# A graph layer and expert layer kernel: general branch moved behind the main pass, first six tiles fed from SBUF, W shifted on ScalarE, edge rows staged at another pace

**Trace summary.** How to read it: one execution, slowest core, us unless ns; L and a number is a source line. 1 busy time by engine, 2 the same in 40 slices (tenths; PEclk the granted TensorE clock), 3 DMA queues, 4 the chain that set the end, 5 groups by cost and what they waited for, 6 DMA issues and landing times.

```text
span 732.1 us, 14661 instructions
## 1 busy us (share of the span) xinstructions
PE 648.0 (89%) x3668; PEld 554.9 (76%) x3669; DVE 590.4 (81%) x1916; ACT 348.6 (48%) x702; POOL 407.7 (56%) x935
## 2 busy tenths in 40 slices
PE   4834668888888988888999999999999999999986
PEld 4612566777777777777888888888888888888875
DVE  8774588898898898898888888888887888888763
ACT  2234445554544445454554555555555555555441
POOL 1435976666666666665555554555555555555541
PEclk9977689999999999999999999999999999999999
DMA  7342335444344444443243333324233333322011
GB/s 183 102 135 73 116 92 170 145 142 131 126 138 140 134 125 144 140 132 115 87 121 95 115 101 102 114 86 128 87 115 101 105 111 93 122 86 88 29 44 45
DMA packets 45411, 81.59 MB, mean 111 GB/s; under 512 B 10215, under 2 KB 10344, under 8 KB 45380
## 3 DMA queue, kind: packets, MB, share of 16 engines
q1 hardware_dynamic: 43620, 75.49, 33.3%
q0 software_dynamic: 1760, 5.77, 3.0%
HBM read 49.93 MB, written 31.31 MB: 111 GB/s over the span
## 4 chain that ended last, share of the span: by engine, by line
PE 68%; DVE 17%; issue 7%; POOL 5%; DMA 2%; ACT 1%; DVEq 0%; ACTq 0%; POOLq 0%
PE bank L875 55%; PE bank L869 3%; PE bank L900 3%; DVE st L1048 2%; PE bank L860 2%; PE bank L917 2%; DVE split L1190 1%; DVE g_scale L1100 1%; DMA xg<-in_x_dram,csrc 1%; POOL g_rstd L518 1%; DVE g_stats L1061 1%; POOL rstd L525 1%; DVE g_shift L1102 1%; PE bank L918 1%; DVE both L1012 1%
## 5 line engine op out<-in xcount | busy, mean ns | idle before, releaser
L875 PE MATMUL bank<-wH,split 128*128 128x512 f32 x632 | 214.2, 400 | 0.0
L875 PE MATMUL bank<-w1H,split 128*128 128x296 f32 x632 | 146.9, 306 | 7.1 <-DVE split L1195 7.1
L875 PEld LDWEIGHTS bank<-wH,split 128*128 128x128 f32 x632 | 120.9, 191 | 25.8
L875 PE MATMUL bank<-wL,split 128*128 128x512 f32 x316 | 127.2, 403 | 0.0
L875 PEld LDWEIGHTS bank<-w1H,split 128*128 128x128 f32 x632 | 111.1, 196 | 11.7 <-issue 7.9
L585 POOL TENSOR_TENSOR both<-both,xr 128x512 f32<-128x512 f32 x79 | 101.2, 1281 | 3.3 <-ACT both L725 1.8
L699 ACT ACTIVATE ex<-top 128x1 f32<-128x1 f32 x79 | 23.3, 295 | 160.9 <-DVE top L1213 160.9
L725 ACT ACTIVATE both<-bank,dis 128x512 f32<-128x512 f32 x79 | 54.5, 690 | 93.5 <-PE bank L875 93.5
L732 ACT ACTIVATE w_nat<-both,shift,rstd 128x512 f32<-128x512 f32 x79 | 64.5, 816 | 67.1 <-DVE shift L1164 67.1
L875 PE MATMUL bank<-w2H,hH 128*128 128x512 f32 x158 | 64.9, 411 | 33.5 <-issue 17.0
L525 POOL TENSOR_TENSOR rstd<-ve,half 128x1 f32<-128x1 f32 x158 | 87.0, 551 | 12.4
(11 more groups left out here) (172 smaller groups left out, 1477.2 us busy)
## 6 DMA issues: line engine op xcount, KB each, us to landing
win<-edge_rows SPq DMA_DIRECT2D x79, 258.0 KB, 2.8
xr<-in_x_dram SPq DMA_DIRECT2D x78, 256.0 KB, 2.8
out_dram<-both SPq DMA_DIRECT2D x78, 256.0 KB, 2.1
edge_rows<-staged SPq DMA_DIRECT2D x20, 516.0 KB, 2.9
w_nat<-in_L_gnn_W_dram SPq DMA_DIRECT2D x1, 1024.0 KB, 7.3
w_nat<-in_L_ffn_W_dram SPq DMA_DIRECT2D x4, 128.0 KB
w_nat<-in_L_ffn_W_dram SPq DMA_DIRECT2D x1, 512.0 KB
edge_rows<-staged SPq DMA_DIRECT2D x1, 258.0 KB, 5.0
```

The costliest lines, as they stand in the source:

```text
L875: last = mm(out, l, r, start=(i == 0), stop=(i == len(groups) - 1))
```

**Starting point.**

| what | value |
|---|---|
| median of 3 runs | 734.64 us |
| the profiled execution | 734.2 us |
| its span in the trace | 732.1 us |
| TensorE matmul busy | 648.0 us (89%) |
| VectorE busy | 590.4 us (81%) |
| GpSimd busy | 407.7 us (56%) |
| ScalarE busy | 348.6 us (48%) |
| mean granted clock of TensorE | 0.963 of full speed |
| chain that ended last | TensorE 68%, VectorE 17%, issue 7%, GpSimd 5% |

**Computes.**

```python
# x: [10000, 512], src, dst: [12500]
def graph(x, src, dst, W, b):                    # x already layer-normed
    deg = segment_sum(ones, src_with_loops)
    dis = rsqrt(deg)
    h = x @ W.T + b
    return relu(segment_sum((dis[src] * dis[dst])[:, None] * h[src], dst))
def experts(x, Wg, bg, W1, b1, W2, b2, Ws1, bs1, Ws2, bs2):   # x already layer-normed
    weights, selected = top_k(x @ Wg + bg, 2)
    comb = scatter(softmax(weights), selected)   # [10000, 8]
    h = relu(einsum('sd,edf->sef', x, W1) + b1)
    y = einsum('sef,efd->sed', h, W2) + b2
    return einsum('se,sed->sd', comb, y) + 0.5 * (relu(x @ Ws1 + bs1) @ Ws2 + bs2)
x = x + graph(layernorm(x), src, dst, W, b)
out = x + experts(layernorm(x), ...)
```

**Patch.** The general program is no longer a second copy of the pipeline. The short pipeline always runs; where a tile is crowded, each engine runs a serial pass over all tiles behind it that overwrites the output. The flag is loaded after step 5 (step 11 on the DMA queue). Tiles 0 to 5 take their edges by four matmuls from the first two blocks, which are also kept in SBUF (`first_rows`), and no longer from windows in device memory. W is shifted by row in its natural layout on ScalarE and then transposed a second time on TensorE; before, GpSimd subtracted a mean row from the turned W. Of the lookup of `dis` for the edges (`dis_of_rows`), one of five groups stays ahead of the pipeline by need, the others go into steps 0 to 3, and the counts of edges into steps 0 to 2. Blocks 2 to 4 are staged in steps 1, 2 and 4, and from step 6 on one in every second step, up to step 35. The shift of W1 moves from step 0 ahead of the pipeline. There are 4 warm-up matmuls where there were 14.

```diff
-LEAD = 5
-WARM_UP = 14
-STAGED = (K - LEAD) // 3
+WARM_UP = 4
+LEAD = 2
+OWN = 6
+STAGE_AT = {1: 2, 2: 3, 4: 4}
+PREPARE_AT = {0: 2, 1: 3, 3: 4, 5: 5}
+GATHER_AT = {2: 5, 4: 6}
+LOW_AT = {2: 2, 3: 3, 5: 4}
...
-            for c in range(DC):
-                pool.wait_ge(s_meanc, 1)
-                nc.gpsimd.tensor_tensor(w_nat[:, c, :], w_turned[:, c, :], v_mean[:], ALU.subtract).then_inc(s_wv, 1)
...
+            for o in range(DC):
+                nc.scalar.activation(w_nat[:, o, :], w_nat[:, o, :], ACT.Identity, bias=row_shift[:, o:o + 1]).then_inc(s_wv, 1)
...
+            pe.wait_ge(s_wv, DC)
+            for c in W_ORDER:
+                for o in range(DC):
+                    last = pe.transpose(bank[4 + c][:, o * P:(o + 1) * P], w_nat[:, o, c * P:(c + 1) * P], ident)
+                last.then_inc(s_wt2, 1)
...
+                if t.known() and t.c < OWN:
+                    pe.wait_ge(s_first, FIRST)
+                    for k in range(FIRST):
+                        for h in range(2):
+                            last = mm(pS[:], hot_own[:, t.c % 2, k, :], first_rows[:, k, h, 0:D], start=(k == h == 0),
+                                      stop=(k == FIRST - 1 and h == 1))
+                    last.then_inc(s_sum, 1)
                 else:
-                    pe.wait_ge(s_hotw, t.number(1))
                     mm(pS[:], hot[:, t.c % 3, :], win[:, t.c % 3, 0:D], start=True, stop=True).then_inc(s_sum, 1)
...
-            pe.wait_ge(s_rows, 1)
-            flag = pe.value_load(crowded[0:1, 0:1], min_val=0, max_val=1)
-            with pe.If(flag > 0):
-                program(True)
-            with pe.Else():
-                program(False)
+            def load_flag():
+                flags.append(pe.value_load(crowded[0:1, 0:1], min_val=0, max_val=1))
+
+            steps(pe, step, RING, T + S_F2, after_known=load_flag)
...
+            with pe.If(flags[0] > 0):
...
+                general_tiles(pe, general)
...
             def step(s, staging):      # VectorE
...
+                if rows:
+                    edge_scale(rows)
+                if prepared and not early:
+                    edge_stats(prepared)
...
+                if s.known() and s.c < RING:
...
+                    if s.c + 1 < K // J4:
+                        dis_of_rows(s.c + 1)
+                    if s.c == 2:
+                        counts()
...
-                    if prepares(s, staging):
-                        edge_scale(staged_in(s).plus(1))
```

More of the change, by code:

```diff
@@ L320, in rows_of, with in_step, staged_in, prepared_in @@
             return Rows(s.regs, s.c // 2 + c)
-        def staged_in(s):
+        def in_step(s, staging, table, even, ahead):
             if s.known() and s.c < RING:
[L325 to L334, removed]
+                return Rows(None, table[s.c]) if s.c in table else None
+            return rows_of(s, ahead) if staging == ALL and s.c % 2 == even else None
+        def staged_in(s, staging):
+            return in_step(s, staging, STAGE_AT, 0, LEAD)
+        def prepared_in(s, staging):
+            return in_step(s, staging, PREPARE_AT, 1, LEAD + 1)
+        def gathered_in(s, staging):
+            return in_step(s, staging, GATHER_AT, 0, LEAD + 2)
+        def lowered_in(s, staging):
+            return in_step(s, staging, LOW_AT, 1, LEAD)
         def registers(eng, i):
             return eng.snap(i * RING), eng.snap(i * 16), eng.snap(i * 32), eng.snap(i * 3)
-        def steps(eng, body, first, last, ahead=1, stage_until=None, between=None):
+        def steps(eng, body, first, last, ahead=1, staged=(0, 0), after_known=None):
             start, stop = first // RING, first // RING + (T - ahead - first) // RING
-            middle = start if stage_until is None else stage_until
-            staging = stage_until is not None
             for s in range(first):
-                body(Tile(None, s), staging)
-            for a, b in ((start, middle), (middle, stop)):
+                body(Tile(None, s), ALL)
+            if after_known is not None:
+                after_known()
+            full, part = max(staged[0], start), max(staged[0] + staged[1], start)
+            for a, b, staging in ((start, full, ALL), (full, part, PART), (part, stop, NONE)):
                 if b > a:
@@ L352, in steps, with general_tiles @@
                         for u in range(RING):
-                            body(Tile(regs, u), staging and a == start)
-                if b == middle and between is not None:
-                    between()
+                            body(Tile(regs, u), staging)
             for s in range(stop * RING, last):
[L357 to L366, removed]
+                body(Tile(None, s), NONE)
+        def general_tiles(eng, body):
+            with eng.Fori(0, T - 1) as i:
+                body((eng.snap(i * 1), eng.snap(i * 16), eng.snap(i * GEN_WINDOWS), eng.snap(i * GEN_WINDOWS * 16), eng.snap(i * G_DVE), eng.snap(i * G_POOL), eng.snap(i * G_PE)), P)
+            t = T - 1
+            body((t, t * 16, t * GEN_WINDOWS, t * GEN_WINDOWS * 16, t * G_DVE, t * G_POOL, t * G_PE), LAST)
         block = ctx.enter_context(nc.Block())
@@ L405, in _ @@
                 sp.dma_start(w2_nat[r + FE + NE:r + G3, 2, :], bs2.rearrange("(a d) -> a d", a=1)).then_inc(s_w2, 16)
[L407 to L414, removed]
+            for t in range(4, RING):
                 load_x(Tile(None, t))
@@ L443, in store @@
                 sp.dma_start(out[bass.ds(t.number() * P, n), :], ob[0:n, t.c % 3, :]).then_inc(s_out[t.c % 3], 16)
[L445 to L470, removed]
@@ L472, in _, with all_stored, step @@
-            flag = sp.value_load(crowded[0:1, 0:1], min_val=0, max_val=1)
-            with sp.If(flag > 0):
-                program(True)
-            with sp.Else():
-                program(False)
-            for i in range(3):
-                sp.wait_ge(s_out[i], 16 * len(range(i, T, 3)))
+            def all_stored():
+                for i in range(3):
+                    sp.wait_ge(s_out[i], 16 * len(range(i, T, 3)))
+            def step(s, staging):
+                known = s.known() and s.c < 2 * RING
+                if s.exists() and s.at_least(RING):
+                    load_x(s)
+                if known and s.c < FIRST:
+                    store_rows(Rows(None, s.c))
+                if known and s.c == OWN:
+                    store_rows(Rows(None, 2))
+                    sp.wait_ge(s_pad_st, 16)
+                    sp.wait_ge(s_fkeys, 16 * FIRST)
+                    sp.wait_ge(s_rows, 1)
+                if s.exists() and s.at_least(OWN):
+                    needed = []
+                    if known and s.c == OWN:
+                        needed = [Rows(None, k) for k in range(3)]
+                    elif staging != NONE and s.c % 2 == 0:
+                        needed = [rows_of(s, -1)]
+                    load_window(s, needed)
+                if known and s.c >= OWN and s.c % 2 == 1:
+                    store_rows(rows_of(s, 0))
+                elif not known and s.c % 2 == 1 and (staging == ALL or staging == PART and s.c < 4):
+                    store_rows(rows_of(s, 0))
+                if s.back(STORE_LAG).exists():
+                    store(s.back(STORE_LAG))
@@ new lines, in _, with general @@
+            flags = []
+            def load_flag():
+                flags.append(sp.value_load(crowded[0:1, 0:1], min_val=0, max_val=1))
+            steps(sp, step, 2 * RING, T + STORE_LAG, staged=(6, 1), after_known=load_flag)
+            def general(at, n):
+                t, t16, tw, tw16, tdve, tpool, tpe = at
+                sp.dma_start(xr[0:n, 0, :], x[bass.ds(t * P, n), :]).then_inc(s_gx, 16)
+                with sp.Fori(0, GEN_WINDOWS) as w:
+                    sp.wait_ge(s_gused, w + (tw + 1))
+                    sp.dma_start(win[:, 0, :].bitcast(F32), edge_rows[bass.ds(w * 2 * WIN, 2 * WIN), :]).then_inc(s_gwin, 16)
+                sp.wait_ge(s_gdve, tdve + G_DVE)
+                sp.dma_start(out[bass.ds(t * P, n), :], ob[0:n, 0, :]).then_inc(s_gout, 16)
@@ L481, in _ @@
+            with sp.If(flags[0] > 0):
+                all_stored()
+                general_tiles(sp, general)
+                sp.wait_ge(s_gout, 16 * T)
+            all_stored()
         @block.gpsimd
@@ L617, in step @@
                         third_group()
-            def general_rows(k):
-                indices(k.plus(2), FIRST + 5)
-                edge_rsqrt(k.plus(1))
-                gather(k.plus(2))
-                edge_low(k)
-            pool.wait_ge(s_rows, 1)
-            flag = pool.value_load(crowded[0:1, 0:1], min_val=0, max_val=1)
-            with pool.If(flag > 0):
-                edge_rsqrt(Rows(None, FIRST))
-                all_rows(pool, general_rows)
-                steps(pool, step, RING, T + S_GATE, ahead=2)
@@ L672, in edge_high @@
             def edge_high(k):
-                if not k.known() or k.c >= 3:
+                if k.known() and k.c < 5:
```

(180 more changed lines are left out.)

592 lines of the change are left out of this document (316 added, 276 removed).

**Estimate beforehand.** Bounds: waits between engines in the prologue and first six steps, VectorE and what it waits for in staging steps, TensorE afterwards. Terms -14 - 6 + 9 + 1 = -10 us gave about 724 us, range 715 to 732.

**After the run.** New time over old: 0.9444, so faster.

| | before | after |
|---|---|---|
| median | 734.63 us (4 runs, 732.84 to 735.1) | 693.66 us (4 runs, 692.01 to 694.45) |
| ratio | | 0.9444, 95% interval 0.9419 to 0.9468 |
| the profiled execution, its span | 734.2 us, 732.1 us | 694.16 us, 692.3 us |

The account below looks back on a forecast made before the run.

Parts of the forecast that it names:

- third term of the sum: Staging steps: staging runs to step 35, not 29; six more steps at 1.5 us more, 9 us lost.
- first six steps: Steps of about 10 us: W1 shift and gather waits leave the chain, against some 6 us added; net about 6 us saved.
- prologue: Ahead of the first steps: TensorE's turn of tile 0 moves from 57.02 to about 43 us, 14 us saved.
- The flag's 3.51 us: Prologue, ahead of the turn of tile 0: the flag costs VectorE 3.51 us of issue.
- The 1 us set aside: At the loop's door: loading the flag there may cost 1 us.
- The other side: Lookups, counts and four-matmul sums lengthen first six steps by about 10 us, blocks wait for stores: 738 us; slower: 0.08.

**Why the prediction was wrong.**

The direction was right, the size was not: 724 us in 715 to 732 us was forecast, 693.66 us was measured. The step that failed is the third term of the sum, the price of a staging step, that is a step in which a block of edge rows is prepared. The prediction read 8.9 us for a step with staging and 7.4 us without it, took the 1.5 us between them as fixed, charged six more such steps with 9 us, and put the 24 steps in which both kernels stage at no change. These 24 steps became 16.4 us shorter, and the six cost 0.8 us. The change itself took about half of the price away: a staging step fell from 8.9 to 8.2 us (24 steps in 213.17 and 196.78 us), and a step without staging stayed at 7.5 us (42 steps in 315.00 and 314.68 us).

**The main cause.** In the kernel before, VectorE computed the scale and the shift of a staged block at the end of the odd step. There it waited 0.57 us for GpSimd's root, and then both operations, which handle one number per partition, ran until GpSimd's addition and subtraction of 512 columns ended: 1.11 and 1.36 us instead of about 0.2 us. VectorE set the pace of these steps, and TensorE waited for it: from 120 to 320 us the chain that ended last held 56.1 us of VectorE, and after the change none. The diff moves the two to the head of the next step. That move alone, made in the kernel before, took it from 734.58 to 715.85 us; the move alone undone in the kernel after took it from 693.66 to 714.97 us. So some 19 to 21 of the 41 us hang on it. Nearly all of the rest lies in the earlier start of tile 0 (11.1 us between the two traces) and in the first six steps (11.45 us). That two tensor inputs are what makes VectorE wait was shown at the old place: with one tensor input each, and the other operands as one scalar per partition, they took 0.20 to 0.28 us beside the same GpSimd operations, and the kernel took 710.59 us. The Trainium skill (SBUF — State Buffer, section Who interferes with whom) says that a VectorE instruction with two SBUF inputs contends with a GpSimd instruction that reads SBUF. The traces agree, with 1.11 us against 0.21 us for the scale.

**The hint was there.** In the chain of the kernel before, scale and shift of a block, operations on 128x1 numbers, stand with over 1 us again and again (11 such pieces, 13.3 us, from 120 to 320 us). The prediction read the step's length and VectorE's share of busy time (88 of 100 us) and took "busy" for work. And in the diff it read where the scale went as a matter of order, with no price.

**The extra steps.** The six further staging steps were to cost 9 us. From tile 30 to 36 the kernel after is 0.82 us slower. At 0.7 us each, the price that is left, the six steps cost some 4 us (an estimate from the two step times above), and two of them were still long in the kernel before (9.79 and 8.70 us, against 7.5 us).

**The prologue.** 14 us were forecast for the start of tile 0, and 11.1 us lie between the two traces. That is no clear miss, since traces of one and the same prologue differ by 2 us and more. VectorE's addition for tile 0 starts at 56.28 us in the trace of before, and at 56.95 and 58.59 us in two variants that leave the prologue as it is; with the new prologue it starts at 45.18 us after, and at 42.95 us in the variant with the scale moved back. The path behind the last part of `dis` (the roots of the degrees that weigh each edge) became 14.6 us shorter, as thought: blocks in SBUF, one lookup in place of five, no flag. It took 23.3 to 23.8 us in the first three traces and 8.8 and 8.1 us in the other two. The prediction left out the path ahead of it. In the two traces this became 3.5 us longer, by the row means of W, 40 matmuls with one column each, which end at 30.67 us where the column means ended at 27.02 us. But the granted clock from 20 to 30 us differed too, 0.65 against 1.00. In the other traces the last part of `dis` is ready at 33.2 and 34.9 us with the old prologue and at 34.9 us with the new one, at clocks of 1.00, 0.83 and 0.79. So how much of the 3.5 us the change itself cost stays open. The flag's 3.51 us were right: without the flag, the branch and the general program the kernel before took 731.54 us, 3.0 us less, with its steps as long as ever. A second copy of the program costs the steps nothing here. The 1 us set aside for loading the flag behind step 5 does not show: tile 5 to 6 took 6.83 us, less than any later staging step.

**The first six steps.** 6 us net were forecast, 11.45 us came. The waits for gathers were read from the chain as 3.5 us each; the chain counts a gather from its issue, and VectorE itself sat idle for the five of them 10.2 us in all, two times for only 0.7 us. With the gather issued first in its step, the kernel before had none of these waits left and gained 5.2 us in these steps. GpSimd's subtraction then ran beside VectorE's shift, which took 1.35 us in place of 0.22 us. The W1 shift, 3.07 us on the chain before, costs 2.0 us when put back in step 0. The rest, about 4 us, fits three blocks staged in place of six, against lookups and counts that are new there; that was not tried alone.

**The other side.** The forecast allowed for 738 us, with lookups and counts making the first steps longer. They are on the chain now (the row starts with 3.05 us), and the step with the counts is longer (tile 3 to 4: 14.07 us, before 11.10 us), but the four other steps from tile 1 to tile 6 became 2.1 to 6.2 us shorter each.

**What to carry to other kernels.**

Before the price of a step is taken as fixed, look for operations that are far too long for their size, and for what ends when they end. A VectorE operation of 128x1 numbers with two tensors from SBUF took 1.1 to 1.4 us beside GpSimd operations of 512 columns here; moved half a step, or written with one tensor and scalars per partition, it took 0.15 to 0.28 us. A wait seen on a chain need not come back in full when it is removed: here 10.2 us of waits for gathers gave 5.2 us, and other operations became longer in their place.

**What the runs showed of the hardware that was not expected.**

An operation with one tensor input took long beside GpSimd, too. In the kernel after, the row starts (1x80 numbers, one tensor and two scalars) took 3.05 us:

```profile
69.88 3.05 DVE L1349 TENSOR_SCALAR row<-after_all,fits 1x80 int32<-1x80 f32 x1
...
70.34 1.29 POOL L604 TENSOR_TENSOR staged<-g_z,staged 128x512 f32<-128x512 f32 x1
71.58 1.29 POOL L570 TENSOR_TENSOR w_nat<-w_nat,w 123x512 f32<-123x512 f32 x1
```

They ended with the second of these GpSimd operations, at 72.93 against 72.87 us, and did so in the other two traces with the same code (3.03 and 3.07 us). Operations of that kind on 128x1 numbers took 0.20 to 0.28 us. The Trainium skill (SBUF — State Buffer, section Who interferes with whom) names a second way into that contention, VectorE's modes with two ports, which `tensor_scalar` can enter; that the long one was in such a mode is not shown here.

A wait of TensorE may cost more than its length. In the kernel before, the windows from 244 to 252 us and its chain there:

```profile
244.00:248.00 4.00, 2.17 (x10) 1.45 (x10) 3.86 (x16) 3.58 (x8) 1.65 (x7) 1.00 0.41 160
248.00:252.00 4.00, 4.00 (x16) 3.60 (x15) 2.29 (x9) 1.43 (x3) 2.74 (x6) 0.57 0.62 169
```

```profile
245.64 1.80 issue
247.44 5.04 PE bank L875 x19
...
256.91 3.52 PE bank L875 x19
```

TensorE was busy for 2.17 of 4 us, and in the next 4 us its granted clock was 0.57 of full speed, near the lower of its two levels (1.2 and 2.4 GHz). The same 19 matmuls of a step took 5.04 us there and 3.52 us at full clock. That the wait brought the lower clock on was not tried. From 120 to 400 us the mean clock before was 0.98, so the lower clock can have cost some 2% of these steps, by that estimate 4 us of the 213 us from tile 6 to tile 30. In the kernel after, with shorter waits, the granted clock is 1.00 in every stretch from 120 us on.

With one tensor input in scale and shift, the kernel took 311.64 us from tile 36 to tile 78, where it ran the same instructions as the kernel before in 315.00 us. What makes these steps 1% shorter stays open.
